# Two attention layers: output projections as filler matmuls, split over more head pairs

**Profile.** How to read it: one execution, slowest core, us unless ns; L and a number is a source line. 1 busy time by engine, 2 the same in 40 slices (tenths; PEclk the granted TensorE clock), 3 DMA queues, 4 the chain that set the end, 5 groups by cost and what they waited for, 6 DMA issues and landing times.

```text
span 3391.6 us, 86607 instructions; the slowest of 8 cores (3382.5 to 3391.6 us)
## 1 busy us (share of the span) xinstructions
PE 3028.7 (89%) x36296; PEld 1400.9 (41%) x36296; DVE 2312.2 (68%) x4106; ACT 1955.4 (58%) x2331; POOL 42.4 (1%) x83
## 2 busy tenths in 40 slices
PE   5888889999998999889878888899999989898896
PEld 3444344444453443333334443444444434333333
DVE  5766696544667878877567667964446678788674
ACT  3888851000248999994148887600002599999831
POOL 0000000000000000000000000000000000000000
PEclk9999999999999999999889999999999999999998
DMA  7111116220000111033661110153100011110334
GB/s 161 25 28 28 28 30 100 46 50 1 1 15 21 38 26 32 18 68 76 161 174 28 28 31 25 29 97 60 36 1 1 16 24 39 32 25 18 64 76 131
DMA packets 81400, 159.86 MB, mean 47 GB/s; under 512 B 45394, under 2 KB 45522, under 8 KB 77172
## 3 DMA queue, kind: packets, MB, share of 16 engines
q0 software_dynamic: 10608, 78.84, 13.7%
q1 hardware_dynamic: 70404, 75.47, 7.7%
HBM read 214.22 MB, written 17.30 MB: 68 GB/s over the span
## 4 chain that ended last, share of the span: by engine, by line
PE 62%; DVE 16%; ACT 11%; issue 7%; DMA 3%; ACTq 0%; SPq 0%; DVEq 0%
PE ps L1331 24%; PE ps L1134 20%; ACT pool L1629 9%; PE ps L1194 6%; DVE pool L1928 3%; PE ps L1422 2%; PE ps L1176 2%; DVE pool L1936 2%; DMA xres<-x 1%; PE ps L981 1%; PE ps L1162 1%; DVE xres L2320 1%; PE ps L954 1%; PE ps L1407 1%; PE ps L1270 1%
## 5 line engine op out<-in xcount | busy, mean ns | idle before, releaser
L1629 ACT ACTIVATE pool<-ps,negc 128x1024 bf16<-128x1024 f32 (+3 forms) x1664 | 1647.5, 1071 | 149.5 <-PE ps L1194 103.9
L1134 PE MATMUL ps<-pool 64*64 64x512 bf16 (+2 forms) x16760 | 1333.8, 354 | 131.9 <-DVE pool L1936 52.3
L1331 PE MATMUL ps<-pool 128*128 128x512 bf16 x4096 | 900.2, 380 | 7.3 <-DVE xres L2101 7.1
L1134 PEld LDWEIGHTS ps<-pool 64*64 64x64 bf16 x16760 | 495.7, 105 | 707.6 <-PE ps L1134 301.2
L1928 DVE TENSOR_TENSOR pool<-pool 128x1024 bf16<-128x1024 bf16 x960 | 657.0, 685 | 127.9 <-ACT pool L1629 107.5
L1194 PE MATMUL ps<-pool 64*64 64x512 bf16 (+3 forms) x6656 | 642.1, 368 | 42.1 <-ACT pool L1629 40.5
L2101 DVE SCALAR_TENSOR_TENSOR xres<-ps,w,xres 128x512 f32<-128x512 f32 x512 | 378.6, 749 | 385.0 <-PE ps L1331 384.9
L1331 PEld LDWEIGHTS ps<-pool 128*128 128x128 bf16 x4096 | 395.2, 98 | 491.9 <-issue 15.8
L1134 PE MATMUL ps<-pool,auxb 64*64 64x512 bf16 (+3 forms) x3000 | 508.3, 368 | 37.2 <-DVE pool L1945 14.7
L1566 ACT ACTIVATE lnv<-mv,cst 128x2 f32<-128x2 f32 x48 | 14.5, 302 | 656.1 <-DVE mv L1785 656.1
L1194 PEld LDWEIGHTS ps<-pool 64*64 64x64 bf16 x6656 | 226.0, 107 | 136.8 <-ACT pool L1629 90.8
(11 more groups left out here) (190 smaller groups left out, 2089.7 us busy)
## 6 DMA issues: line engine op xcount, KB each, us to landing
pool<-row_sums SPq DMA_DIRECT2D x256, 128.0 KB, 2.9
pool<-w_exp POOLq DMA_DIRECT2D x16, 2048.0 KB, 16.3
xres<-x SPq DMA_DIRECT2D x16, 1024.0 KB, 9.6
out<-xres SPq DMA_DIRECT2D x16, 1024.0 KB, 7.5
pool<-w_l1qk POOLq DMA_DIRECT2D x16, 512.0 KB, 5.7
pool<-w_l0o POOLq DMA_DIRECT2D x2, 2048.0 KB, 18.1
z<-pool SPq DMA_DIRECT2D x256, 2.0 KB, 1.7
pool<-w_l1v POOLq DMA_DIRECT2D x8, 512.0 KB, 5.8
```

Of the source, the lines that this page charges most:

```text
L1134: ins = pe.go(pe.e.matmul(out[64 * c:64 * c + 64], lhs[64 * h:64 * h + 64, 64 * c:64 * c + 64], rhs[c][64 * h:64 * h + 64], start=start an ...
L1331: ins = pe.go(pe.e.matmul(self.bank(b), self.pl(P1 + c * 2048 + t * 128, 128), self.pl(self.EXPERT_AT[ex] + c * 1024 + nh * 512, 512), sta ...
L1629: ac.go(ac.e.activation(at[:, :, c0:512], src, AF.Exp, bias=self.negc[:, hp % 2:hp % 2 + 1], scale=1.0)).then_inc(self.t_ex[L].sem)
```

**Starting point.**

| | before |
|---|---|
| time, median of the runs | 3392.95 us |
| the profiled execution: time | 3393.19 us |
| the profiled execution: span of the slowest core (3) | 3391.6 us |
| spans of the eight cores | 3382.5 to 3391.6 us |
| granted TensorE clock, mean of each core | 0.979 to 0.982 |
| PE busy | 3028.7 us (89%) |
| DVE busy | 2312.2 us (68%) |
| ACT busy | 1955.4 us (58%) |
| chain of waits: PE / DVE / ACT / issue / DMA | 62% / 16% / 11% / 7% / 3% |

**Task.**

```python
# layer 0: causal attention with low-rank projections, then 8 experts
x = x + _L0_attn_ref(_layernorm(x), ...)      # ends in: out @ W_o
x = x + _L0_ffn_ref(_layernorm(x), ...)       # sum over e of w[e] * (x @ expert_w[e] + b)
# layer 1: full attention, then attention over the 64 best groups of 16 tokens
x = x + _L1_attn_ref(_layernorm(x), ...)      # ends in: ctx @ W_out.T + b_out
x = x + _L1_ffn_ref(_layernorm(x), ...)

def attention(q, k, v):                       # 16 heads of 64, 2048 x 2048 scores
    probs = softmax(q @ k.T / 8)              # layer 0: causal
    return (probs @ v).reshape(S, 1024)       # ctx, the input of the output projection
```

**Change tried.** The tuple of each plan that held the number of early pieces now holds four values: `first` (pieces of a first part), `split` (pieces done as filler in all), `early_tiles` (the tiles that have a first part) and the head pairs that hold the first part. Layer 0, (3, 6, 16, (4, 5, 6)): pieces 0 to 2 of all 16 tiles in head pairs 4, 5 and 6, pieces 3 to 5 in head pair 7, pieces 6 and 7 behind the attention. Layer 1, (4, 6, 8, (6,)): pieces 0 to 3 of tiles 0 to 7 in head pair 6, pieces 4 and 5 of those tiles and pieces 0 to 5 of tiles 8 to 15 in head pair 7, pieces 6 and 7 behind it as before. Filler matmuls of the output projection per sequence, before and after:

| | head pairs 4 to 6 | head pair 7 | behind the attention |
|---|---|---|---|
| layer 0 | 0, then 96 | 96, then 96 | 160, then 64 |
| layer 1 | 0, then 64 (all in 6) | 192, then 128 | 64, then 64 |

A tile and half with two parts is added to x twice by VectorE: 32 more additions (128x512) in layer 0, 16 more in layer 1. Layer 1's head pair 6 has 5 slots without fillers instead of 26. The first half of layer 1's output weights is loaded earlier, into room that the q, k and v weights leave (P4); the small `v_fr` load into P4 waits for the last filler.

```diff
--- before.py
+++ after.py
@@ -112,13 +112,14 @@
 
 P0, P1, P2, P3, P4, P5, P6, P_END = (0, 16384, 32768, 40960, 53248, 59392,
                                      63488, 67584)
-PLAN0, PLAN1 = (True, 2, 2, 2, 3), (False, 8, 8, 4, 6)
+OUT0 = (3, 6, 16, (4, 5, 6))
+OUT1 = (4, 6, 8, (6,))
+PLAN0, PLAN1 = (True, 2, 2, 2, OUT0), (False, 8, 8, 4, OUT1)
 LAG = 1
 SUM_LAG = 3
 RING = 6
 BEAM = 24
 BLOCKS = (0, 2, 1, 3)
-SPARE6 = 26
 INVERT_AT = ((4.5, 12.0), (8.0, 14.5))
 
 
@@ -182,8 +183,8 @@
 
 
 
-    def __init__(self, causal, mm_k, mm_v, run, split):
-        self.spare = [5] * 6 + [5 if causal else SPARE6, 5]
+    def __init__(self, causal, mm_k, mm_v, run, out):
+        self.spare = [5] * 6 + [5, 5]
         self.blocks = BLOCKS if causal else (0, 1, 2, 3)
         self.slots = []
         for hp in range(8):
@@ -195,7 +196,9 @@
         n = len(self.slots)
         self.n = n
         self.run = run
+        first, split, self.early_tiles, early_in = out
         self.split = split
+        self.parts = {"wa": (0, first), "w": (first, split), "wf": (0, split)}
         self.last = {s[0:2]: i for i, s in enumerate(self.slots)}
         self.adds, self.sums_at = {}, [[] for _ in range(n + 8)]
         self.n_runs, self.run_of = 0, {}
@@ -229,7 +232,7 @@
                     + [("nq", hp, 0)] + v[h:] + [("nb", hp, 0)])
 
         size = {"k": mm_k, "q": mm_k, "v": mm_v, "nk": 2, "nq": 2, "nb": 1,
-                "w": split}
+                "wa": first, "w": split - first, "wf": split}
 
         def enter(g):
             self.groups[g] = len(self.order)
@@ -261,7 +264,12 @@
         for hp in range(8):
             begins = self.last[(hp - 1, 3)] + 1 if hp else 0
             new = proj(hp + 1) if hp < 7 else [
-                ("w", t, oh) for t in range(NT) for oh in range(2)]
+                (self.last_out(t), t, oh) for t in range(NT) for oh in range(2)]
+            if hp in early_in:
+                halves = [(t, oh) for t in range(self.early_tiles) for oh in range(2)]
+                k, m = early_in.index(hp), len(early_in)
+                new += [("wa", t, oh) for t, oh in halves[
+                    len(halves) * k // m:len(halves) * (k + 1) // m]]
             if hp == 0:
                 new = [("v", 0, t) for t in range(v0, NT, 2)] + new
             todo += new
@@ -270,6 +278,10 @@
         sizes = [size[g[0]] for g in todo]
         self.schedule(todo, sizes, since, due, (NT - v0) // 2 * mm_v)
         self.n_groups = len(self.order)
+
+    def last_out(self, t):
+
+        return "w" if t < self.early_tiles else "wf"
 
     def row_steps(self, L):
 
@@ -649,7 +661,7 @@
         self.d_be = d("be", 2)
         self.d_wqk = (d("wqk_even", 4), d("wqk_odd", 4))
         self.d_wv, self.d_bv = d("wv", 4), (d("bv_even", 2), d("bv_odd", 2))
-        self.d_w1o = d("w1o", 4)
+        self.d_w1e, self.d_w1o = (d("w1o_0"), d("w1o_2")), d("w1o_4", 2)
         self.d_fq, self.d_fk, self.d_fv, self.d_fo = d("fq", 4), d("fk"), d("fv"), d("fo")
         self.d_fs1, self.d_fvr, self.d_exm = d("fs1"), d("fvr"), d("exm")
 
@@ -837,6 +849,7 @@
             self.sp_row_sums(sp, s, 1)
             sp.wait_ge(self.t_cx[1], s, p1.n - 1)
             sp.dma(self.plf(P3 + 8192, 2048), self.d["w_fs1"], self.d_fs1)
+            sp.wait_ge(self.t_fl[1], s, p1.n_groups - 1)
             sp.dma(self.plf(P4, 513),
                    self.d["v_fr"][0].partition_broadcast(128), self.d_fvr)
             for b in range(4):
@@ -919,16 +932,25 @@
                     po.dma(self.pl(P4 + 4096, 2048), self.d["w_l1v"][pair + 1],
                            self.d_wv)
                     self.pool_bv(po, s, pair + 1)
+            po.wait_ge(self.t_fl[1], s, p1.groups[("q", 6, 3)])
+            po.dma(self.pl(self.w1o_at(0), 2048), self.d["w_l1o"][:, 0:2048],
+                   self.d_w1e[0])
+            po.wait_ge(self.t_fl[1], s, p1.groups[("v", 3, 14)])
+            po.dma(self.pl(self.w1o_at(2), 2048), self.d["w_l1o"][:, 2048:4096],
+                   self.d_w1e[1])
             po.wait_ge(self.t_fl[1], s, p1.groups[("nb", 7, 0)])
-            for at, w, ev in ((P0, "w_l1o", self.d_w1o),
-                              (P0 + 8192, "w_fq", self.d_fq)):
-                for j in range(4):
-                    if j:
-                        po.wait_ge(ev, s, j - 1)
-                    elif w == "w_fq":
-                        po.wait_ge(self.d_w1o, s, 3)
-                    po.dma(self.pl(at + j * 2048, 2048),
-                           self.d[w][:, j * 2048:j * 2048 + 2048], ev)
+            for j in range(2):
+                if j:
+                    po.wait_ge(self.d_w1o, s, j - 1)
+                po.dma(self.pl(self.w1o_at(4 + 2 * j), 2048),
+                       self.d["w_l1o"][:, 4096 + j * 2048:6144 + j * 2048],
+                       self.d_w1o)
+            po.wait_ge(self.d_w1o, s, 1)
+            for j in range(4):
+                if j:
+                    po.wait_ge(self.d_fq, s, j - 1)
+                po.dma(self.pl(P0 + 8192 + j * 2048, 2048),
+                       self.d["w_fq"][:, j * 2048:j * 2048 + 2048], self.d_fq)
             po.wait_ge(self.t_cn[1], s, 31)
             po.dma(self.pl(P3, 8192), self.d["w_fv"], self.d_fv)
             po.dma(self.pl(P2, 8192), self.d["w_fk"], self.d_fk)
@@ -1049,10 +1071,22 @@
                                             for q in (j, j + 2)))
         elif kind == "nb":
             pe.wait_ge(self.t_m8[L], s, 2 * n + 1)
-        elif kind == "w":
-            pe.wait_ge(self.d_w0o if L == 0 else self.d_w1o, s, 0 if L == 0 else j // 2)
-            pe.wait_ge(self.t_cn[L], s, (plan.split - 1) * 4
-                       + plan.blocks.index(n // 4))
+        elif kind in plan.parts:
+            c0, c1 = plan.parts[kind]
+            c = c0 + j
+            if L == 0:
+                pe.wait_ge(self.d_w0o, s, 0)
+            elif c < 4:
+                pe.wait_ge(self.d_w1e[c // 2], s, 0)
+            else:
+                pe.wait_ge(self.d_w1o, s, c // 2 - 2)
+            pe.wait_ge(self.t_cn[L], s, (c1 - 1) * 4 + plan.blocks.index(n // 4))
+
+    def w1o_at(self, c):
+
+        if c < 4:
+            return P4 + (c // 2) * 4096 + (c % 2) * 1024
+        return P0 + c * 1024
 
     def pe_operands(self, L, u):
 
@@ -1099,8 +1133,9 @@
                      (self.pl(sq, 512), self.pl(sq + 1024, 512)), j == 0)]
         if kind == "nb":
             return [(self.bank(b, 8), self.ones, (self.m8, self.m8), True)]
-        x = (P0 if L == 0 else P1) + j * 2048 + n * 128
-        rhs = self.pl((P2 if L == 0 else P0) + j * 1024 + m * 512, 512)
+        c = plan.parts[kind][0] + j
+        x = (P0 if L == 0 else P1) + c * 2048 + n * 128
+        rhs = self.pl((P2 + c * 1024 if L == 0 else self.w1o_at(c)) + m * 512, 512)
         return [(self.bank(b), self.pl(x, 128), (rhs, rhs), j == 0)]
 
     def pe_ends(self, L, u):
@@ -1401,12 +1436,12 @@
                     else:
                         pe.wait_ge(self.t_ex[1], s, p1.n - 1)
                     pe.wait_ge(self.s_brow, 0, 0)
-                    pe.wait_ge(self.d_w1o, s, 3)
+                    pe.wait_ge(self.d_w1o, s, 1)
                     for c in range(p1.split, 8):
                         pe.wait_ge(self.t_cn[1], s, 4 * c + k // 4)
                         pe.go(pe.e.matmul(
                             self.bank(2 + oh), self.pl(P1 + c * 2048 + k * 128, 128),
-                            self.pl(P0 + c * 1024 + oh * 512, 512),
+                            self.pl(self.w1o_at(c) + oh * 512, 512),
                             start=c == p1.split, stop=False))
                     pe.go(pe.e.matmul(self.bank(2 + oh), self.ones[0:2, :],
                                       self.brow[:, oh * 512:oh * 512 + 512],
@@ -1902,6 +1937,8 @@
                   ).then_inc(self.t_gv[L].sem)
         else:
             t, oh = n, m
+            if kind == "w" and t < plan.early_tiles:
+                dv.wait_ge(self.t_fe[L], s, plan.groups[("wa", t, oh)])
             if L:
                 dv.wait_ge(self.u_res, s, t)
             else:
@@ -1997,7 +2034,7 @@
 
         def wo2(t):
             for oh in range(2):
-                dv.wait_ge(self.t_fe[0], s, p0.groups[("w", t, oh)])
+                dv.wait_ge(self.t_fe[0], s, p0.groups[(p0.last_out(t), t, oh)])
                 dv.wait_ge(self.c_wo, s, 2 * t + oh)
                 xs = self.x(t, oh * 512, 512)
                 dv.go(dv.e.tensor_tensor(xs, xs, self.bank(2 + oh), ALU.add)
@@ -2199,7 +2236,7 @@
 
         for k in range(NT):
             for oh in range(2):
-                dv.wait_ge(self.t_fe[1], s, p1.groups[("w", k, oh)])
+                dv.wait_ge(self.t_fe[1], s, p1.groups[(p1.last_out(k), k, oh)])
                 dv.wait_ge(self.f_wo, s, 2 * k + oh)
                 xs = self.x(k, oh * 512, 512)
                 dv.go(dv.e.tensor_tensor(xs, xs, self.bank(2 + oh), ALU.add)
```

**Forecast.** ScalarE's exponentials were taken to pace attention where fillers are few, with VectorE nearly full behind layer 0. Net 3 us in layer 0 plus 5 in layer 1, 8 a sequence, 16 for two: 3377 us, range 3357 to 3396.

**Effect.** Slower: a run takes 1.2% more time than it did.

The changed kernel is slower. Over the undisturbed runs it takes 1.0115 times as long as before, with a 95% interval of 1.0094 to 1.0137; the profiled executions are 3423.83 us after and 3393.19 us before.

The account below looks back on a forecast made before the run.

Parts of the forecast that it names:

- The tail behind layer 0: Behind layer 0's attention: 96 matmuls leave, some 23 us of TensorE; VectorE nearly full, so only 5 of 90 us return.
- Head pairs 4 to 6 of layer 0: Layer 0 attention: 96 added matmuls and 32 more additions charged 2 us, as TensorE has some 7 us in 40 free.
- Layer 1: Layer 1 attention: last head pair gains 7 us giving up 64 fillers, head pair 6 loses 2 us, net 5 us.
- The other side: Layer 0 head pairs 4 to 6: added matmuls cost full 0.24 us each, about 3419 us; slower by over 2%: 0.02.

**Why the prediction was wrong.**

**The outcome and its main cause.** The prediction was 3377 us, 16 us faster; the kernel became 32 us slower by the cores' medians (3387.8 to 3420.0 us). The change moved 96 matmuls per sequence from a stretch where they cost next to nothing into one where they cost most of their own time. Behind layer 0's attention VectorE sets the pace: with three of the five contraction pieces that are computed there (96 matmuls per sequence) left out of the kernel before and nothing else changed, it took 0.9994 (0.9962 to 1.0025) of its time. In head pairs 4 to 6 the same number of matmuls made the three head pairs 17 us longer per sequence (123.0 to 140.0 us).

**The tail behind layer 0: right reading, too generous.** The prediction read VectorE as nearly full there, and of the 23 us of TensorE's work taken away it expected 5 us to come back, in a tail that it put at 90 us. From the last exponential to the end of expert 0 it is 138 to 140 us, and 0.3 us came back. Why 5 us should come back was not worked out. A full TensorE was not a second limit. TensorE and VectorE were busy 49.30 and 47.42 us of the second 50 us behind the last exponential before the change, but only one of them set the pace: with 32 of VectorE's additions in the changed kernel cut from 679 to 212 ns (14.9 us of work) the stretch shrank by 16.4 and 16.2 us, while 96 fewer matmuls in the kernel before shrank it by 0.9 us in the mean. The sign of it stood in the trace before: VectorE idled 1.3 us in front of these 32 additions, and TensorE 4.6 us in front of their matmuls, waiting for the additions. The Trainium skill, in Perfetto Trace Analysis, section Identifying the Most-Contended Engine, says that VectorE's occupancy is a fair measure of how near it is to its limit and that the busy share of TensorE's matmuls is not a good one. By that TensorE's 49.30 us is no proof of a limit, and the runs agree: 96 matmuls fewer brought 0.9 us.

**Head pairs 4 to 6 of layer 0: the step that failed.** The prediction charged 2 us for 96 more matmuls, because TensorE seemed to have 7 us in 40 free and because head pair 7, with 96 such matmuls, still kept ScalarE busy for 8.43 of 10 us. They cost 17 us. Both grounds were bad.
- The free time was not for filling: with the load up by 22.4 busy us TensorE's idle time fell only from 22.6 to 17.4 us over the three head pairs. The columns that the change adds there are 22.1 us, counted from the plan at 0.213 us per 512, and the stretch grew by 77% of that. With the added matmuls cut from 512 to 64 columns, 6.8 to 6.9 us came back; as they run side by side with others, that takes 9.4 us of columns away by the plan (an estimate). With VectorE's 32 added additions cut from 512 to 64 columns (15 of 22 us of their work) 2.4 us came back. An order in which half as many slots have a matmul that runs alone, without a partner, brought nothing. These runs price parts of the 17 us; what makes up the rest was not taken apart.
- Head pair 7 does not hold 96 filler matmuls in its slots. 28 of them run after the last exponential, where 11 of the 32 additions stand in the trace before, the last of them ending 10.2 us after it. The 68 that do run in its slots are near the 54 to 62 fillers (projections and the new ones) that each of head pairs 4 to 6 holds after the change. Its 44.1 us beside their 41.0 before was a price to be read, and no sign of free room. Yet that price is too low as well: 3.1 us for some 42 fillers more would make about 7 us of 96 (an estimate). Head pair 7 runs 34.6 us of columns by its plan in 44.1 us, while head pairs 4 to 6 now take 46 to 47 us for 31.0 to 33.1 us of columns. So columns alone do not give the time of a head pair, and why these three cost more was not tried; the cause of that part stays open.

**Layer 1: the mechanism right, a term mis-sized.** Forecast were 7 us gained in head pair 7, which gives up 64 filler matmuls, and 2 us lost in head pair 6, which takes them, net 5. Head pair 7 gained 5.8 and 6.7 us, near the forecast. Head pair 6 lost 8.9 and 8.4 us, and this is the term that was mis-sized. Unforeseen was a gain of 3.6 to 3.8 us behind the last exponential: there, the plan before leaves 16 filler matmuls undone and the plan after only one. Net, layer 1 gained 0.5 us in the first sequence and 2.1 in the second. Why 64 matmuls cost 8.4 to 8.9 us in head pair 6 was not tried. The trace shows only the waits: ScalarE's for scores and TensorE's weight loads' for a filler's addition, each with one long wait (5.2 and 4.4 us), and VectorE's additions' for the filler matmuls:

```profile
ACT pool L1664 <- PE ps L1229: 12.0, 14, 5.2
DVE xres L1947 <- PE ps L1169: 8.3, 10, 1.7
PEld ps L1169 <- DVE xres L1947: 7.4, 8, 4.4
```

**The other side was named, and too low in weight.** The prediction's strongest way to a slower kernel was that each matmul added to head pairs 4 to 6 costs its full time, 3419 us. That is what happened, at 77% of the added columns instead of all of it, and with less from the tail and from layer 1 than that sum allowed: 0.3 and 0.5 to 2.1 us where it had 5 and 5. That 3419 us lies close to the measured time is in part luck, since these misses partly cancel. Its chance of slower by over 2% was rightly small; the fault was a range that ended at 3396 us although this rival stood beside it.

**A rival that looked good and fell.** In the tail TensorE ran 37.5 us at its lower level (1.2 GHz) against 5 to 10 us before, on all eight cores, which looks like the missing gain. With matmuls whose product is overwritten put back in the first eight of the 16 tiles, the half clock fell to 17 us and the stretch did not shrink (140.1 against 138.4 us). That alone does not exclude the clock, since the added matmuls are as much work as the better clock gives back, some 10 us each (an estimate). But VectorE is busy 93.9 to 95.1 of the first 100 us with 5 to 10 us at the lower level as with 37.5, so at most some 6 us could have come of a better clock, and the 16 us came when VectorE's additions were narrowed. The Trainium skill, in TensorE: Matmul & The Clock Gate, section A second HAM failure mode: psum-queue depth-cycling, tells of small idle gaps between groups of matmuls that make the clock oscillate. The trace agrees: the granted clock in 10 us stretches from 3.7 us behind the last exponential on reads 0.99, 0.67, 0.68, 0.50, 0.80, 0.83, 1.00, 0.83, and TensorE waited 6.5 us for VectorE in front of the matmuls of pieces 6 and 7 alone. The Trainium skill, on the same page, section Terms, prices throttled time at half of it, which would be some 15 us for the 30 us here (an estimate); no such loss showed, since another engine paced the stretch.

**What to carry to other kernels.**

Before work is moved out of a stretch, take it out and look: one run with the 96 matmuls left out shows a relief of under 1 us. Where two engines are both over 90% busy, look at which of them waits for the other: here VectorE's additions waited 1.3 us for matmuls and those matmuls 4.6 us for additions, and VectorE set the pace. The idle time of an engine is not room for filler. A neighbouring, heavier stage gives a better price if one counts what runs inside it, not what the plan assigns to it; but here even that gave some 7 us where 17 were paid, so the load itself has to be tried.

**What the runs showed of the hardware.**

- Fewer matmuls brought a lower clock and left the time the same: with 96 matmuls taken out of a stretch of 139 us that VectorE paces, TensorE's time at 1.2 GHz rose from 5 to 10 us to 36 to 38 us. With VectorE relieved by 14.9 us it fell to 10 to 14 us, TensorE's work being the same.
- An addition on VectorE of a PSUM bank to the residual takes 679 ns for 128x512 and 212 ns for 128x64: (679 - 212) / 448 = 1.04 ns per column, and about 145 ns that do not depend on the width.
